# A windowed attention whose masks move from TensorE to VectorE, with its tile loop written out

## The diff under test

The mask multiplications are taken out. In place of one maximum per pair, VectorE runs one operation per head that adds an fp32 mask of 0 or 1e30 to the scores in PSUM, writes them back, and keeps the minimum; the queries are projected with the opposite sign, so the minimum is the negated maximum and the exponential scales by -1. There are three value tiles, and ScalarE writes the projected values straight into the one that the next tile will use. All eight copies of transposed probabilities of a tile are on ScalarE, where four were on VectorE. The loop over tiles is written out.

```diff
 def emptier(s):
     if s[0] == "T":
-        return ("dve", "act")[s[1] % 2]
+        return "act"
...
-        own_mask = st.sb("own_mask", [P, P], BF16)
-        before_mask = st.sb("before_mask", [P, P], BF16)
-        even_masks = st.sb("even_masks", [P, NT // 2, P], BF16)
+        masks = st.sb("masks", [P, 2, 2, P])
...
-        raw = st.sb("raw", [P, 3, J])
+        raw = st.sb("raw", [P, 2, J])
-        v = [st.sb(f"v{u}", [P, J]) for u in range(2)]
+        v = [st.sb(f"v{k}", [P, J]) for k in range(3)]
...
         def tiles(eng):
-            for i in rounds(eng, NT // 2 - 1):
-                for u in range(2):
-                    yield 2 * i + u, u, i, steps
-            yield NT - 2, 0, NT // 2 - 1, ending_steps
-            yield NT - 1, 1, NT // 2 - 1, last_steps
+            for t in range(NT):
+                yield t, t % 2, t // 2, steps if t < NT - 2 else (ending_steps, last_steps)[t % 2]
+
+        def mask_of(t):
+            first = t % (NT // B) == 0
+            return masks[:, 0 if first else 1, :, :].rearrange("p r k -> p (r k)")
...
# TensorE, scores
-                        mask = (even_masks[:, bass.ds(i, 1), :], before_mask[:, :].unsqueeze(1))[u]
-                        for role, (mask, keys) in enumerate(((mask, kd[1 - u]), (own_mask[:, :].unsqueeze(1), kd[u]))):
+                        for role, keys in enumerate((kd[1 - u], kd[u])):
                             scores = pss[p % 2][:, :, role * P:(role + 1) * P]
-                            pe.matmul(scores, keep["identity16"][:, :], mask.to_broadcast([P, 2, P]), start=True, stop=False)
                             for a, b in PARTS:
-                                ins = pe.matmul(scores, qt[a][:, p, :], keys[b][:, p, :, :], start=False,
+                                ins = pe.matmul(scores, qt[a][:, p, :], keys[b][:, p, :, :], start=(a, b) == PARTS[0],
                                                 stop=(a, b) == PARTS[-1])
...
# ScalarE, projections taken out of PSUM
-                wait(act, (q_rotated, k_rotated, v_moved)[n // 2], t + 1)
-                act.activation(raw[:, n // 2, (n % 2) * CH:(n % 2 + 1) * CH], psw[bank][:, :], ACT.Copy,
-                               scale=DH ** -0.5 if n < 2 else 1.0).then_inc(work_taken["act"], 1)
+                half = slice((n % 2) * CH, (n % 2 + 1) * CH)
+                if n < 4:
+                    wait(act, (q_rotated, k_rotated)[n // 2], t + 1)
+                    into = raw[:, n // 2, half]
+                else:
+                    wait(act, pv_done, PAIRS * t)
+                    into = v[(t + 1) % 3][:, half]
+                act.activation(into, psw[bank][:, :], ACT.Copy, scale=-DH ** -0.5 if n < 2 else 1.0
+                               ).then_inc(work_taken["act"], 1)
...
# ScalarE, exponential
-                                                 accum_out=rows[:, e, p:p + 1])
+                                                 scale=-1.0, accum_out=rows[:, e, p:p + 1])
-                        if p == 1:
-                            wait(act, pv_done, PAIRS * t)
-                            wait(act, work_taken["act"], work.emptied("act", t))
-                            act.copy(v[u][:, :], raw[:, 2, :]).then_inc(v_moved, 1)
...
# VectorE, maximum
-                        vec.tensor_reduce(top[:, :, p], pss[p % 2][:, :, :], X, ALU.max, negate=True).then_inc(top_ready, 1)
+                        for e in range(2):
+                            scores = pss[p % 2][:, e, :]
+                            ins = vec.tensor_tensor_reduce(out=scores, in0=scores, in1=mask_of(t), scale=1.0, scalar=HIGHEST,
+                                                           op0=ALU.add, op1=ALU.min, accum_out=top[:, e, p:p + 1])
+                        ins.then_inc(top_ready, 1)
...
# VectorE, copies of transposed probabilities
-                        if s[0] == "T" and emptier(s) == "dve":
-                            wait(vec, t_ready, turns.filled(t) + r + 1)
-                            wait(vec, pv_done, PAIRS * t + max(s[1] - 1, 0))
-                            vec.tensor_copy(pt[:, s[1] % 2, :, :], pst[r % 2][:, :, :]).then_inc(turn_taken["dve"], 1)
```

More of the change, by code:

```diff
@@ L36 @@
 NEG = -1e30
+FAR = 1e30
+HIGHEST = 3.0e38
 HD = D // H
@@ L1513, in stage_windows @@
         pv_done, ot_ready, y_ready, out_ready = st.sem("pv_done"), st.sem("ot_ready"), st.sem("y_ready"), st.sem("out_ready")
-        q_rotated, k_rotated, v_moved = st.sem("q_rotated"), st.sem("k_rotated"), st.sem("v_moved")
+        q_rotated, k_rotated = st.sem("q_rotated"), st.sem("k_rotated")
         sig_ready, res_step = st.sem("sig_ready"), st.sem("res_step")
@@ L1600, in _ @@
             low_rows(0, 0)
[L1602 to L1613, removed]
+            ch.link(pool.memset(masks[:, :, :, :], 0.0))
+            ch.link(pool.affine_select(out=masks[:, :, 1, :], in_=masks[:, :, 1, :], compare_op=ALU.is_ge, fill=FAR, base=0,
+                                       pattern=[[0, 2], [-1, P]], channel_multiplier=1))
+            ch.link(pool.affine_select(out=masks[:, 1, 0, :], in_=masks[:, 1, 0, :], compare_op=ALU.is_ge, fill=FAR, base=0,
+                                       pattern=[[1, P]], channel_multiplier=-1))
+            ch.link(pool.memset(masks[:, 0, 0, :], FAR))
+            pool.memset(v[2][:, :], 0.0).then_inc(pool_set, 1)
             low_rows(1, 1)
@@ L1722, in _ @@
                         if p == 0:
-                            pe.wait_ge(v_moved, t + 1)
+                            pe.wait_ge(work_taken["act"], work.emptied("act", t))
                             wait(pe, ot_ready, 2 * t)
@@ L1729, in _ @@
                                 h = 2 * p + e
-                                ins = pe.matmul(pso[e * DH:(e + 1) * DH, p % 4, :], v[(u + 1 + role) % 2][:, h * DH:(h + 1) * DH],
+                                ins = pe.matmul(pso[e * DH:(e + 1) * DH, p % 4, :], v[(t + 2 + role) % 3][:, h * DH:(h + 1) * DH],
                                                 pt[:, p % 2, 2 * e + role, :], start=(role == 0), stop=(role == 1))
@@ L1804, in _ @@
                     elif s[0] in ("T", "R"):
-                        if s[0] == "T" and emptier(s) == "act":
+                        if s[0] == "T":
                             wait(act, t_ready, turns.filled(t) + r + 1)
@@ L1838, in _ @@
             vec.wait_ge(keys_cleared, 1)
+            vec.wait_ge(pool_set, 1)
             def rotate(n, t, taken, table, landed):
@@ L1909, in _ @@
                     elif s[0] in ("T", "R"):
-                        if s[0] == "T" and emptier(s) == "dve":
-                            wait(vec, t_ready, turns.filled(t) + r + 1)
-                            wait(vec, pv_done, PAIRS * t + max(s[1] - 1, 0))
-                            vec.tensor_copy(pt[:, s[1] % 2, :, :], pst[r % 2][:, :, :]).then_inc(turn_taken["dve"], 1)
-                        elif s[0] == "R":
+                        if s[0] == "R":
                             low_turned(s[1], t, 4 * (t + 1) + s[1] + 1, r % 2, 1 - u)
```

## The computation

```python
qkv = x @ W_qkv                                   # 256 -> 3 * 16 heads * 64
bq, bk, bv = windows of q * dh ** -0.5, of k and v with the window before
bq, bk = rotary(bq), rotary(bk)
sim = jnp.einsum('bhwid,bhwjd->bhwij', bq, bk)    # 128 x 256 per window and head
causal_mask = (bq_t < bq_k) | (bq_t > bq_k + ws)
sim = jnp.where(causal_mask | pad_mask, -max, sim)
attn = jax.nn.softmax(sim, axis=-1)
out = jnp.einsum('bhwij,bhwjd->bhwid', attn, bv)
s = merged_heads(out) @ W_out
g = silu(top-2 mixture of 8 experts, 256 -> 256)
x = x + s * g
```

## Where the time went without the edit

| | |
|---|---|
| time, median of three runs | 2654.65 us |
| profiled execution, its own time | 2632.49 us |
| its span | 2630.8 us |
| TensorE busy over the span | 2418.7 us (92%) |
| VectorE busy | 1848.7 us (70%) |
| ScalarE busy | 1410.8 us (54%) |
| GpSimd busy | 927.0 us (35%) |
| mean granted TensorE clock | 0.961 |

### Its profile

One profiled execution on the slowest core, in us unless ns is written; L12 is line 12 of the kernel. 1 busy time (PEld: TensorE's weight loads), 2 busy tenths in 40 slices (PEclk: granted clock), 3 DMA queues, 4 the chain that ended last, 5 costly groups with the idle time before them and its releaser, 6 DMA issues. The chain is left out here.

```text
span 2630.8 us, 46834 instructions
## 1 busy us (share of the span) xinstructions
PE 2418.7 (92%) x15908; PEld 1554.5 (59%) x15908; DVE 1848.7 (70%) x3682; ACT 1410.8 (54%) x2776; POOL 927.0 (35%) x910
## 2 busy tenths in 40 slices
PE   5769999999999999699965799999999999999999
PEld 4622333333333333188855677777777777777777
DVE  7768888888888887143367577767677777777676
ACT  3514556666666666665433455554555555555544
POOL 2031010111122111043352555455554455554554
PEclk9859999999999999899976899999999999999999
DMA  3772133240413400233184000000000000000000
GB/s 124 186 173 31 17 50 40 29 61 22 63 37 61 61 24 7 85 120 121 65 267 153 13 13 14 13 13 9 11 13 13 13 13 9 11 13 13 13 10 7
DMA packets 140296, 132.47 MB, mean 50 GB/s; under 512 B 50321, under 2 KB 128151, under 8 KB 140176
## 3 DMA queue, kind: packets, MB, share of 16 engines
q1 hardware_dynamic: 110992, 101.63, 17.2%
q10 hardware_dynamic: 23680, 12.59, 1.9%
q0 software_dynamic: 5504, 16.69, 1.7%
HBM read 84.43 MB, written 46.14 MB: 50 GB/s over the span
## 5 line engine op out<-in xcount | busy, mean ns | idle before, releaser
L903 DVE TENSOR_REDUCE a_best<-a_ring 128x1 f32<-128x512 f32 (+3 forms) x1280 | 699.1, 603 | 138.9 <-PE a_ring L709 83.0
L815 ACT ACTIVATE a_probs<-a_pss 128x1024 f32<-128x1024 f32 (+3 forms) x640 | 556.1, 895 | 398.5 <-PE a_pss L757 388.3
L1791 ACT ACTIVATE w_probs<-w_pss,w_top 128x256 f32<-128x256 f32 x512 | 239.5, 477 | 378.1 <-DVE w_top L1879 363.7
L1626 POOL TENSOR_TENSOR w_probs<-w_probs,w_inv 128x512 f32<-128x512 f32 x256 | 301.3, 1177 | 394.3 <-DVE w_inv L1885 385.0
L668 POOL TENSOR_SCALAR_AFFINE_SELECT a_probs<-a_probs 128x256 f32<-128x256 f32 x256 | 102.9, 408 | 773.3 <-ACT a_probs L815 771.5
L1649 PE MATMUL w_psw<-wqkv,w_xr 128*128 128x512 f32 x1152 | 300.3, 397 | 11.6 <-POOL w_xr L1583 11.6
L1689 PE MATMUL w_pss<-w_kd,w_qt 128*128 128x256 f32 x1536 | 277.6, 309 | 0.0
L1879 DVE TENSOR_REDUCE w_top<-w_pss 128x2 f32<-128x512 f32 x256 | 176.8, 691 | 140.7 <-PE w_pss L1689 139.7
L709 PE MATMUL a_ring<-g_kb,g_qa 96*128 96x512 bf16 (+3 forms) x640 | 227.7, 369 | 47.6 <-PEq L221 30.0
L709 PE MATMUL a_ring<-a_kb,a_qa 96*128 96x512 bf16 (+3 forms) x640 | 218.4, 350 | 16.0 <-DVE a_best L903 12.2
L1649 PEld LDWEIGHTS w_psw<-wqkv,w_xr 128*128 128x128 f32 x1152 | 204.6, 189 | 47.3 <-POOL w_xr L1583 12.1
(11 more groups left out here) (232 smaller groups left out, 4170.2 us busy)
## 6 DMA issues: line engine op xcount, KB each, us to landing
e_w<-in_w SPq DMA_DIRECT2D x16, 1024.0 KB, 7.8
qk_parts<-p_parts SPq DMA_DIRECT2D x32, 384.0 KB, 3.9
g_kb<-qk_parts SPq DMA_DIRECT2D x24, 256.0 KB, 8.9
g_qa<-qk_parts SPq DMA_DIRECT2D x96, 64.0 KB, 13.2
a_kb<-qk_parts SPq DMA_DIRECT2D x24, 256.0 KB, 8.6
a_qa<-qk_parts SPq DMA_DIRECT2D x96, 64.0 KB, 13.6
p_xin<-in_x SPq DMA_DIRECT2D x8, 512.0 KB, 5.3
v_rows<-p_vout SPq DMA_DIRECT2D x8, 512.0 KB, 5.2
```

The lines of the kernel that those rows point to most:

```text
L815: act.activation(probs[:, idx % 4, :, lo:CH], pss[idx % 2][:, :, lo:CH], ACT.Exp).then_inc(exp_done, 1)
L903: vec.tensor_reduce(best[:, i // TC, h * TC + i % TC, k:k + 1], bank[:, 0:keys], X, ALU.max).then_inc(ring_taken, 1)
L1626: pool.tensor_tensor(probs[:, p % 4, :, :], probs[:, p % 4, :, :], inv[:, :, p:p + 1].to_broadcast([P, 2, 2 * P]), ALU.mult).then_inc(p_re ...
L1791: ins = act.activation(probs[:, p % 4, e, :], pss[p % 2][:, e, :], ACT.Exp, bias=top[:, e, p:p + 1], accum_out=rows[:, e, p:p + 1])
```

## On the chip

Run time went down by 1.7%.

The changed kernel takes 2610.68 us, the median of four runs (2606.31 to 2613.78), against 2654.4 us: a ratio of 0.9829, 95% interval [0.9814, 0.9845]. It is 43.7 us, or 1.7%, faster. The profiled execution of the kernel before spent less time in the stages ahead of the one that the change touches than the profiled execution of any other kernel here (the stage's first operation on GpSimd starts at 1448.88 us in it, at 1470.62 us in the trace after, and between 1468.56 and 1475.23 us in the others), so the two spans are not to be subtracted; the tiles inside the stage are.

What follows compares the result with a forecast made beforehand. TensorE, busy all 36.00 us of a tile in the second attention, was taken to set the time. Dropping 512 masks at about 0.09 us each, or 46 us, from 2654.4 us gave 2608 us, range 2588 to 2640.

Steps and rivals of the forecast that it cites:

- The main cause: Second attention: TensorE, busy all 36.00 us of a tile, sets the time; removing 512 mask multiplications saves about 46 us.
- The price of a mask: TensorE's score stream: one mask multiplication is worth 0.03 to 0.12 us, taken as about 0.09 us.
- The lower bound: TensorE: a score multiplication starts 0.03 us after its mask, making a mask worth 0.03 us, 15 us in all.
- The load of VectorE and ScalarE: Second attention, per tile: VectorE stays near 25 us busy, ScalarE reaches about 22 us of 35.
- The 22: ScalarE's forecast busy us per tile, from 19.35 us, with four copies taken over at most 2.8 us.
- The danger that was named: VectorE: masked maximum of 0.97 us gives 32.6 us per tile, TensorE stalls, about 2700 us; slower overall given 0.09.
- so this should be covered: Per pair, masked maxima on VectorE delay the exponential 0.3 us; scores two pairs deep should hide it, costing nothing.
- removes nothing that TensorE waits for: Second attention: value tiles and written-out loop gain nothing, since TensorE has no idle time there.

## Looking back

### Why the prediction held, and the two steps in it that did not

**The main cause.** The kernel became 43.7 us faster (2654.4 to 2610.68 us) because TensorE, which is busy without a gap throughout this stage, no longer multiplies 16 masks per tile. With the masks left out of the kernel before and nothing else changed it took 2609.76 us; with multiplications by a tile of zeros put back into the changed kernel it took 2653.29 us against 2653.53 us for the kernel before. The prediction of 2608 us, with a range of 2588 to 2640, rested on this cause. That it came within 3 us is in part luck: with one maximum per pair, and so without most of the cost that the masked maxima brought, the changed kernel is 47.9 us faster than the one before, where the prediction put the masks at 46 us; and some 5 us that the masked maxima gave back were put at nothing.

**The price of a mask.** The prediction bounded it between 0.03 us (from the start of the mask to the start of the first score multiplication behind it) and 0.12 us (if score multiplications can follow each other at the pace of their weight loads), and took 0.09. It was 0.12 us where the scores follow a projection (a pair takes 0.71 instead of 0.95 us), 0.07 us where they follow the product with the values (0.82 instead of 0.96 us), and over the tile (36.15 - 34.62) / 16 = 0.096 us, measured in the changed kernel with one maximum per pair, where one pair, the third of a tile, still waits with its weight load and takes 0.80 us. The lower bound read too much into one gap: a start recorded 0.03 us after another doesn't say that the first was finished; the time that frees a place for the next group does.

The weight loads differ with the two prices. Before, behind a projection, the weights of a mask were loaded 0.01 us ahead of its multiplication, and TensorE's loader had been idle for 0.27 us; after, behind a projection, the weights of the first score are loaded 0.23 us ahead, and behind the values they start together with it. The Trainium skill, in "TensorE: Matmul & The Clock Gate", section "Architectural detail: the array is 16× 32×32, not 1× 128×128", says that TensorE can pull a weight load ahead of multiplications that are in flight. The trace agrees behind a projection, with 0.23 us, and shows that neither the bf16 load of a mask behind an fp32r projection (0.01 us) nor the fp32r load behind the 64-column weights of the value product was pulled ahead. That the early load makes the lower time is likely but not shown, and what decides whether a load is pulled ahead was not tried.

**The load of VectorE and ScalarE.** Their busy time was forecast near 25 us per tile for VectorE and about 22 for ScalarE, below TensorE's, and came to 24.4 and 20.1 us. The 22 named the copy of the values that ScalarE loses but did not take it off; in the kernel before it is 1.07 us. The masked maximum was priced at 483 ns from an operation with two inputs in the profile; it is 449 ns plus a readout of 140 ns that overlaps the next one, 0.34 to 0.39 us from one start to the next. The danger that was named, a masked maximum of 0.97 us that makes VectorE too slow, did not come.

**The step that failed: "so this should be covered".** The prediction held that the masked maxima delay the exponential by 0.3 us, and that the two score banks cover it. The delay is only 0.15 to 0.18 us (0.95 us from the first masked maximum to the exponential, against 0.80 us before and 0.77 us with one maximum in the changed kernel), but it isn't covered: TensorE waits 0.16 us per tile ahead of the scores of the third pair, whose bank the exponential of the first pair frees. The first pair is the tight one, because VectorE comes to it late, from the output steps of the tile before. Before the change its bank was free some 0.3 us before TensorE needed it (0.34 us in a tile where VectorE's reciprocal, which waits for the same exponentials, started at 2023.36 us and the third pair at 2023.70 us). But without the masks of the pairs ahead TensorE gets there 0.5 us earlier: 8.38 us after the start of the output product before the change, and 7.86 us with the masks left out and the loop written out. The removal of the masks itself used up the slack that was to cover the delay. With one maximum per pair in the changed kernel the wait ahead of the multiplication went, the tile fell from 34.80 to 34.62 us and the kernel to 2605.68 us, so masking on VectorE gives back about 5 us of what it earns on TensorE.

**The step that failed: the written-out loop "removes nothing that TensorE waits for".** That was true before, and stopped being true when TensorE became faster. With only the masks left out and the loop kept, TensorE waited 0.11 to 0.17 us at the same place, because VectorE was late at the maximum: by 0.16 us in the tile that ends a turn (0.50 instead of 0.34 us after the last output step), and by 0.09 us at an output step in the other tile of the turn (0.55 instead of 0.46 us); with the loop written out as well, both delays and the wait went, the tile fell from 34.8 to 34.64 us and the kernel from 2609.76 to 2604.95 us. In the change the two about cancel: the written-out loop brings the first maximum forward by 0.09 to 0.16 us, and masking puts the exponential back by 0.15 to 0.18 us (it starts 6.96 us after the output product in the changed kernel, and 6.92 or 6.98 us with only the masks left out), which is why leaving out the masks alone gives the same time as the whole change.

**What did nothing here.** Moving four copies per tile to ScalarE: with them back on VectorE the changed kernel took 2610.41 us and 34.80 us per tile. The third value tile was not tried by itself, but the kernel without it, with the masks left out and the loop written out, has the shortest tiles beside the kernel with one maximum, so there is no sign that TensorE gains from it.

### What to carry to other kernels

Price an operation in the stream of a full TensorE by the time from one group's start to the next with and without it, not by its listed duration (0.28 us for a mask that was worth 0.096) and not by the gap to the next start (0.03 us). Then follow the tightest instance of the chain behind it, here the first pair of a tile, where VectorE comes late: the busy shares of the engines say nothing of it. Read its slack in us, and take off what the change itself removes ahead of it: 0.3 us of slack did not last where TensorE came 0.5 us earlier. When a bottleneck gets shorter, small delays that cost nothing before (the loop's 0.09 and 0.16 us on VectorE) become waits.

### What the runs showed of the hardware

- The same six score multiplications took 0.71 us behind a projection and 0.82 us behind the product with the values, with the first weights loaded 0.23 us ahead in the one case and together with the multiplication in the other.
- A turn of the loop put 0.16 us (0.50 instead of 0.34 us) between two operations of VectorE, and in the other tile of each turn two others were 0.09 us further apart (0.55 instead of 0.46 us); both went when the loop was written out. The Trainium skill, in "Advanced Engine Details and Errata", section "Control Flow Timing", states about 108 ns for a compare-and-branch; the 0.16 us measured here is longer, and contains whatever else a turn does.
- An elementwise addition with a minimum over 256 elements, in place in PSUM, is followed by a readout of 140 ns on VectorE, yet two of them hold VectorE only 0.12 us longer than one reduction over 512: from the first start to the start of the operation behind, it is 0.73 us (2025.47 to 2026.20 in the trace after) against 0.61 us (2024.85 to 2025.46 in the trace before).
